# Mixer orders, one embedding stage, layernorms inside the stages, and identity matmuls in TensorE's pauses

### Which function is being tuned?

```python
h = tok(x)                                  # patches @ W.T + b
h = jnp.concatenate([h, txt], axis=1)
h = h + L0_attn(_layernorm(h))              # channel_scale from |x|.max over batch and tokens, and |qkv_weight|.max
h = h + L0_ffn(_layernorm(h))               # 8 routed (top 2) + 2 shared SwiGLU experts
h = h + L1_attn(_layernorm(h))              # "mixer", below
h = h + L1_ffn(_layernorm(h))               # layernorm, attention, layernorm, 8 GELU experts (top 2)

# L1_attn, the mixer
z = silu(causal_conv(x @ W_in, conv_w))     # values k, scores s, queries q
p_w = clip(softplus(scale * s + bias) * exp(log_tw), 1e-4, 5000)
phi = k_scaled / (1.0 + abs(k_scaled)) * theta
re, im = k * p_w * cos(phi), k * p_w * sin(phi)
s_re, s_im = cumsum(re) / cumsum(p_w), cumsum(im) / cumsum(p_w)
out = s * conj(q), weighted                 # match
out_n = out * silu(x @ W_gate); rmsnorm(out_n) * w
y_val, y_gate = split(out_n @ W_readout)
return (y_val * sigmoid(y_gate)) @ W_out
```

### Which lines change?

Layernorm is no stage of its own any more: a class `Norm` holds its parts for each engine, and attention, experts and the mixer start with them. The first layernorm and the weight maximum of the smoothing move into embed, which normalises only the core's own tokens, takes sizes of all others on ScalarE (Abs), and halves them by pairwise maxima; embed's loads come chunk by chunk, and the expert weights are issued in attention. `keep_busy` makes TensorE repeat a matmul of the identity (read as bfloat16, 128 x 128 by 256 columns) into bank 7, a fixed number of times. In the mixer, gates, convolutions, spreads, tanh and output products change place and bank, ScalarE takes the absolute value that GpSimd made of two operations, and VectorE's refinement is spread over the loop. Some ScalarE function tables are loaded by hand.

```diff
+    def keep_busy(self, pe, count):
+        unit = self.ident[:, :].bitcast(BF16)
+        for _ in range(count):
+            pe.matmul(self.PS[:, 7, 0:256], unit[:, 0:128], unit[:, :], start=True, stop=True)
...
 def embed: sync
+                sp.dma_start(k.ident[:, :], a["c_ident"]).then_inc(unit_in, 16)
...
-                sp.dma_start(xp[:, :, :], a["patches"].rearrange("(c p) n -> p c n", p=128)).then_inc(patches_in, 16)
-                sp.dma_start(wp[:, :, :], a["tokWT"].rearrange("(c p) n -> p c n", p=128)).then_inc(patches_in, 16)
+                for c in range(KC):
+                    rows = slice(c * 128, (c + 1) * 128)
+                    sp.dma_start(xp[:, c, :], a["patches"][rows, :]).then_inc(chunk_in[c], 16)
+                    sp.dma_start(wp[:, c, :], a["tokWT"][rows, :]).then_inc(chunk_in[c], 16)
...
+                loads(sp)
                 sp.wait_ge(ev, 1)
...
-                loads(sp)
 def embed: vector
-                    for x in tiles:
-                        v.tensor_scalar(tok[0:p, x, :], tok[0:p, x, :], mv[0:p, x, 0:1], rs[0:p, x:x + 1],
-                                        ALU.subtract, ALU.mult).then_inc(normed, 1)
-                    v.wait_ge(normed, tiles[-1] + 1)
-                    v.tensor_reduce(am[0:p, g, :], tok[0:p, cols, :].rearrange("p t d -> p d t"), X, ALU.max,
-                                    apply_absolute_value=True).then_inc(am_ready, 1)
+                def largest(g):
+                    n = groups[g][1] - groups[g][0]
+                    v.wait_ge(normed[g], n)
+                    while n > 1:
+                        h = n // 2
+                        ins = v.tensor_tensor(size_of(g, slice(0, h)), size_of(g, slice(0, h)), size_of(g, slice(n - h, n)), ALU.max)
+                        n -= h
...
+                spread_of(TEXT0)
+                scale_of(TEXT0, 0)
+                spread_of(TEXT1)
+                scale_of(TEXT1, 1)
+                largest(TEXT0)
+                spread_of(IMAGE)
+                scale_of(IMAGE, 2)
+                spread_of(OWN)
+                v.wait_ge(aw.w_in, 16 * len(aw.loads))
+                v.tensor_reduce(k.wmax[:, 0:1], aw.w0[:, :], X, ALU.max, apply_absolute_value=True)
+                scale_of(OWN, 3)
+                for t in range(NTILE):
+                    v.tensor_scalar(xt[:, t, :], row_of(NST + t), mv[0:TP, NST + t, 0:1], rs[0:TP, NST + t:NST + t + 1],
+                                    ALU.subtract, ALU.mult).then_inc(xt_ready, 1)
+                largest(TEXT1)
+                v.tensor_reduce(k.wmax[0:D1, 1:2], aw.w1[0:D1, :], X, ALU.max, apply_absolute_value=True)
+                largest(IMAGE)
 def embed: tensor
+                k.keep_busy(pe, 30)
+                for c in range(KC):
+                    pe.wait_ge(chunk_in[c], 32)
+                    for m in range(NPT):
+                        pe.matmul(k.PS[:, m, 0:D], xp[:, c, m * 128:(m + 1) * 128], wp[:, c, :], start=(c == 0), stop=False)
 def embed: scalar
+                def sizes(g):
+                    for x in range(lo, hi):
+                        act.activation(size_of(g, slice(x - lo, x - lo + 1))[:, 0, :], tok[0:p, x, :], ACT.Abs,
+                                       scale=rs[0:p, x:x + 1], bias=nb[0:p, x:x + 1]).then_inc(normed[g], 1)
...
 class Norm, which has the streams of the old layernorm as methods
+    def tensor(self, pe):
+        for j in range(NTILE):
+            pe.wait_ge(self.xt_ready, j + 1)
+            pe.transpose(k.PS[:, 0, j * TP:(j + 1) * TP], self.xt[:, j, 0:128], k.ident[0:TP, 0:TP])
+            ins = pe.transpose(k.PS[0:D1, 1, j * TP:(j + 1) * TP], self.xt[:, j, 128:D], k.ident[0:TP, 0:TP])
+        ins.then_inc(self.turned, 1)
+        k.keep_busy(pe, 8)
+        self.done(pe)
...
 def attention: tensor
+                if inner:
+                    k.keep_busy(pe, 52)
+                    inner.tensor(pe)
+                else:
+                    k.keep_busy(pe, 36)
                 ready(pe)
 def experts: tensor (the mixer's begins in the same way)
+                k.keep_busy(pe, 28)
+                norm.tensor(pe)
                 router.logits(pe)
...
 def memory_mixer: banks
-        GB = (4, 5, 4, 5, 4, 0, 1, 5, 4, 0, 1, 5)
+        GB = (4, 5, 4, 5, 4, 0, 1, 5, 4, 6, 7, 6)
-        WB, RT, RO, SS, RB, OB = 2, 3, (0, 4), 7, 2, (4, 5)
+        WB, RT, RO, SS, RB, OB = 2, 3, (0, 4), 7, 2, (6, 3)
 def memory_mixer: tensor
-                    if n == 0:
+                    if n < 2:
                         pe.wait_ge(s["z_taken"], NZ)
-                        pe.wait_ge(s["g_ready"], 2 * NKC)
+                        pe.wait_ge(s["g_ready"], (7, 9)[n])
...
-                        pe.wait_ge(s["kept"], 3 * NKC)
+                        pe.wait_ge(s["run_v"], 2 * NKC)
...
+                conv(10)
+                conv(11)
                 spread(0, 0)
                 spread(0, 1)
-                for m in (10, 11, 12):
-                    conv(m)
-                for g in (5, 6, 7, 8):
-                    gate(g)
+                conv(12)
+                gate(5)
+                gate(6)
                 spread(1, 0)
-                for g in (9, 10, 11):
-                    gate(g)
+                gate(7)
+                gate(8)
+                gate(9)
+                gate(10)
                 spread(1, 1)
+                gate(11)
                 for c in range(NKC):
+                    if c + 2 < NKC:
+                        spread(c + 2, 0)
                     readout(c, 0)
...
+                k.keep_busy(pe, 24)
                 for c in range(NKC):
                     for q in range(3):
                         out_product(c, q)
 def memory_mixer: scalar, from the sines on
                 magnitude(0)
                 silu(7)
                 silu(8)
-                trig(1)
                 for g in (3, 4, 5, 6):
                     gate(g)
-                silu(9)
-                silu(10)
+                trig(1)
                 magnitude(1)
...
                     keep(c, 1)
+                    if c == LAST:
+                        tanh(0)
                     keep(c, 2)
 program
-            embed(k, a, first_loads, mw)
-            layernorm(k, "ln1_", k.H)
-            attention(k, "at1_", k.H, aw, smooth=True, pool_work=first_low)
-            layernorm(k, "ln2_", k.H)
-            experts(k, "ex1_", cw, NE + 2, eb, True, True, sync_more=mw.load_part, pool_more=mw.scale)
-        layernorm(k, "ln3_", k.H)
+            embed(k, a, first_loads, mw, aw)
+            attention(k, "at1_", k.H, aw, smooth=True, sync_work=expert_loads, pool_work=first_low)
+            experts(k, "ex1_", cw, NE + 2, eb, True, True, k.H, sync_more=mw.load_part, pool_more=mw.scale)
         memory_mixer(k, "mm_", mw)
...
-            layernorm(k, "ln4_", k.H, keep=k.Zr, loads=aw.load)
-            layernorm(k, "ln5_", k.Zr, gain=(a["ln1_g"], a["ln1_b"]))
-            attention(k, "at2_", k.Zr, aw, sync_work=second_loads, pool_work=second_low)
-            layernorm(k, "ln6_", k.Zr, gain=(a["ln2_g"], a["ln2_b"]), add=(k.H, k.Zr))
+            attention(k, "at2_", k.Zr, aw, sync_work=second_loads, pool_work=second_low, twice=(a["ln1_g"], a["ln1_b"]))
```

More of the change, by code:

```diff
@@ L84, in rows_of, with embed @@
         at += n
-def embed(k, a, loads, mw):
+def embed(k, a, loads, mw, aw):
     nc = k.nc
@@ L97, in embed @@
         tok = k.sb(ctx, "tok", [128, NST, D])
[L98 to L103, removed]
+        mag = k.sb(ctx, "em_mag", [128, NPT, D])
+        st = k.sb(ctx, "em_st", [128, NST + NTILE, 6])
+        mv = k.sb(ctx, "em_mv", [128, NST + NTILE, 2])
+        sd, rs, nb = (k.sb(ctx, "em_" + n, [128, NST + NTILE]) for n in ("sd", "rs", "nb"))
+        xt = k.sb(ctx, "em_xt", [TP, NTILE, D])
+        chunk_in = [k.sem(ctx, f"em_chunk_in{c}") for c in range(KC)]
         text_in = [k.sem(ctx, f"em_text_in{g}") for g in range(2)]
+        fixed_in = k.sem(ctx, "em_fixed_in")
+        unit_in = k.sem(ctx, "em_unit_in")
         consts = k.sem(ctx, "em_consts")
@@ L109, in embed, with row_of, size_of @@
         stats = k.sem(ctx, "em_stats")
[L110 to L113, removed]
+        aggr = [k.sem(ctx, f"em_aggr{g}") for g in range(4)]
+        sd_ready = [k.sem(ctx, f"em_sd_ready{g}") for g in range(4)]
+        rs_set = k.sem(ctx, "em_rs_set")
+        rs_ready = [k.sem(ctx, f"em_rs_ready{g}") for g in range(4)]
+        normed = [k.sem(ctx, f"em_normed{g}") for g in range(3)]
+        halved = k.sem(ctx, "em_halved")
         am_ready = k.sem(ctx, "em_am_ready")
         turned = k.sem(ctx, "em_turned")
+        xt_ready = k.sem(ctx, "em_xt_ready")
+        x_turned = k.sem(ctx, "em_x_turned")
         setup_scalar, setup_vector = mixer_setup(k, ctx, mw)
         cut = NTT // 2
-        groups = ((range(0, cut), TTP), (range(cut, NTT), TTP), (range(NTT, NST), 128))
+        TEXT0, TEXT1, IMAGE, OWN = range(4)
```

(195 more changed lines are left out.)

101 lines of the change are left out of this document (59 added, 42 removed).

### What does the profiler show before the change?

One profiled execution on the slowest core, in us unless ns is written; L12 is line 12 of the kernel. 1 busy time (PEld: TensorE's weight loads), 2 busy tenths in 40 slices (PEclk: granted clock), 3 DMA queues, 4 the chain that ended last, 5 costly groups with the idle time before them and its releaser, 6 DMA issues. The chain is left out here.

```text
span 532.6 us, 8228 instructions; the slowest of 8 cores (516.3 to 532.6 us)
## 1 busy us (share of the span) xinstructions
PE 440.3 (83%) x2929; PEld 333.4 (63%) x2929; DVE 296.7 (56%) x694; ACT 248.7 (47%) x499; POOL 176.6 (33%) x147
## 2 busy tenths in 40 slices
PE   0551799699999999999697599988759978999993
PEld 0430477567777777777364366658737766788883
DVE  3884383455554555555478876949227634544442
ACT  5012444444433444343365667675124526566661
POOL 3000790000554435698099300020006400046430
PEclk9985797689998999999699788998759956999998
DMA  7589300003697997600300000000049000447500
GB/s 191 143 218 288 74 0 2 1 1 108 147 327 236 308 267 179 164 2 2 119 0 1 0 0 2 1 0 1 15 118 266 3 2 7 104 105 156 157 2 21
DMA packets 26980, 49.77 MB, mean 93 GB/s; under 512 B 3931, under 2 KB 19908, under 8 KB 26076
## 3 DMA queue, kind: packets, MB, share of 16 engines
q1 hardware_dynamic: 26940, 49.26, 35.0%
HBM read 48.92 MB, written 0.29 MB: 92 GB/s over the span
## 5 line engine op out<-in xcount | busy, mean ns | idle before, releaser
L998 DVE TENSOR_TENSOR ex_lo<-PS,ex_hi 128x372 bf16<-128x372 f32 x108 | 58.9, 545 | 71.1 <-ACT ex_hi L964 70.6
L662 POOL TENSOR_TENSOR ex_ul<-ex_f 128x1536 bf16<-128x1536 f32 (+1 forms) x18 | 39.2, 2178 | 159.1 <-DMA ex_fd<-ex_down_dram 153.2
L925 PE MATMUL PS<-ex_fd,ex_hi 128*124 128x192 bf16 x324 | 80.9, 250 | 0.9 <-DVE ex_lo L998 0.9
L927 PE MATMUL PS<-ex_fd,ex_lo 128*124 128x192 bf16 x324 | 80.4, 248 | 0.0
L926 PE MATMUL PS<-ex_dl,ex_hi 128*124 128x192 bf16 x324 | 79.3, 245 | 0.0
L964 ACT ACTIVATE ex_hi<-PS 128x372 bf16<-128x372 f32 x108 | 51.9, 481 | 38.5 <-DVE PS L984 37.0
L907 PE MATMUL PS<-ex_xr,ex_f 128*128 128x372 bf16 x168 | 55.6, 331 | 0.0
L906 PE MATMUL PS<-ex_xh,ex_ul 128*128 128x372 bf16 x168 | 55.5, 331 | 0.0
L905 PE MATMUL PS<-ex_xl,ex_f 128*128 128x372 bf16 x168 | 55.5, 331 | 0.0
L908 PE MATMUL PS<-ex_xr,ex_rl 128*128 128x372 bf16 x168 | 55.5, 330 | 0.0
L904 PE MATMUL PS<-ex_xh,ex_f 128*128 128x372 bf16 x168 | 55.4, 330 | 0.1
(11 more groups left out here) (260 smaller groups left out, 906.2 us busy)
## 6 DMA issues: line engine op xcount, KB each, us to landing
ex_f<-ex_up_dram SPq DMA_DIRECT2D x28, 384.0 KB, 8.0
ex_fd<-ex_down_dram SPq DMA_DIRECT2D x18, 576.0 KB, 9.6
ex_f<-ex_up_dram SPq DMA_DIRECT2D x10, 768.0 KB, 6.3
ex_f<-ex_up_dram SPq DMA_DIRECT2D x16, 192.0 KB, 5.8
mm_wr<-mm_wr_dram SPq DMA_DIRECT2D x1, 2304.0 KB, 14.7
mm_wi<-mm_wi_dram SPq DMA_DIRECT2D x2, 1024.0 KB, 12.6
at_w<-at_w_dram SPq DMA_DIRECT2D x4, 480.0 KB, 4.5
tok<-txt_dram SPq DMA_DIRECT2D x2, 924.0 KB, 11.3
```

Of the source, the lines that this page charges most:

```text
L662: po.tensor_tensor(self.ul[:, h, :], self.f0[:, h, :], self.high(self.f0, h, every), ALU.subtract)
L925: pe.matmul(y, hi[:, c % NB, t], dh, start=(c == 0 and j != 1), stop=False)
L927: ins = pe.matmul(y, lo[:, c % NB, t], dh, start=False, stop=(c == IC - 1 and j != 0))
L998: v.tensor_tensor(lo[:, c % NB, :], up_bank(n), hi[:, c % NB, :], ALU.subtract).then_inc(lo_ready, 1)
```

### What were the times without the change?

| | before |
|---|---|
| median of 3 runs | 538.62 us (535.73 to 540.7) |
| profiled execution | 534.4 us |
| its span, slowest core | 532.6 us |
| spans of the 8 cores | 516.3 to 532.6 us |
| granted TensorE clock, mean of that core | 0.879 |
| PE busy | 440.3 us (83%) |
| DVE, ACT, POOL busy | 296.7, 248.7, 176.6 us |
| DMA, mean | 93 GB/s |

### What was expected?

TensorE was taken to bound the expert stages but mostly stand still where the change acts. Embedding 9 + borders 5 + clock 10 + mixer 5 = 29 us, from 538.6 to about 509 us, range 496 to 522.

### What happened to the run time?

New time over old: 0.9452, so faster.

| | before | after |
|---|---|---|
| median of 10 runs | 533.97 us (530.92 to 540.7) | 504.68 us (500.9 to 508.52) |
| ratio | | 0.9452, 95% interval 0.9408 to 0.9495 |
| profiled execution | 534.4 us | 500.9 us |
| its span, slowest core | 532.6 us | 499.1 us |
| spans of the 8 cores | 516.3 to 532.6 us | 492.3 to 499.1 us |

What follows compares the result with a forecast made beforehand.

Steps and rivals of the forecast that it cites:

- The mixer: Mixer: new orders aim at waits of 5.4 us for the gates and 4.0 us for the first output product; 5 us gained.
- VectorE is nearly as busy as TensorE there, so I count half: Mixer: reason for counting only half of the 5.4 and 4.0 us waits, 5 us.
- The clock: Stage starts after pauses: identity matmuls lift the granted clock before real work; 10 us over six starts.
- Embedding: Embedding: expert loads move to attention, first layernorm and weight maximum into embedding's slack; 9 of 11.4 us gained.
- The borders: Other layernorms, 24.8 us of TensorE waits: the serial chain stays, only the stage borders go; 5 us gained.
- 1 us at each of five: Other layernorms: estimated gain for each border removed, 5 us in all.
- The way to a slower kernel: Fixed-count identity matmuls at half speed outlast layernorms: 11 us before second attention, 6 elsewhere; 543 us; slower by over 1%: 0.03.

### Why was the prediction right on the total, and where its terms missed?

The prediction was 509 us from 538.6, that is 29 us or 5.5% less; measured were 504.68 us, ratio 0.9452, against a before of 533.97 in the ten runs, so 29 us. The total was met, but partly by luck, as its terms missed in opposite directions: the mixer brought 12.4 us where 5 was counted, the other three terms together 15 where 24 was counted.

**The mixer, predicted 5 us, is the main cause: 12.4 us.** With the old mixer put back in the changed kernel the ratio rose from 0.9452 to 0.9684. The step that failed was "VectorE is nearly as busy as TensorE there, so I count half": it priced only the two waits of PE that the wait list named, 5.4 us for the gates and 4.0 us for the output products. The reading was wrong for the readouts, where VectorE was busy 7.3 us of 10 and TensorE 9.4. The largest gain, 6.8 us of the total, was in that stretch, where PE looked 93 to 95% busy. There the loop ran over both engines: readout, spread, weighting, match, gating, next readout. VectorE's weighting waited up to 2.6 us a round, 7.4 us in all, for four selector matmuls that stood behind the readout in TensorE's order. Only 0.5 us a round showed up as PE's wait. A round took 7.7 us at the full clock and 9.3 to 9.4 with a spell at 1.2 GHz in it; in the changed kernel it takes 7.2 or less, nearly always at the full clock. By this, about half of the 7.7 us that the readouts gained between the two kernels is the shorter round and half the clock (an estimate: four rounds of 7.7 and two of 6.4 us, as they are without such spells, make 43.7 us, against 47.6 measured and 39.9 after). Moving just those matmuls, sixteen in all, back behind the readouts in the changed kernel made the readouts 49.2 us instead of 39.9 and the kernel 6.8 us slower. The lists of before held it:

```profile
DVE mm_zw L1510 <- PE PS L1241: 7.4, 4, 2.6
```

```profile
308.92 4.02 PE L1267 MATMUL PS<-mm_f,mm_wr 64*128 64x372 f32 x24
...
316.65 5.60 PE L1267 MATMUL PS<-mm_f,mm_wr 64*128 64x372 f32 x24 [0.53 <-DVE mm_f L1555]
...
325.96 5.71 PE L1267 MATMUL PS<-mm_f,mm_wr 64*128 64x372 f32 x24 [0.53 <-DVE mm_f L1555]
```

```profile
315.00:325.00 10.00, 9.47 (x61) 6.86 (x60) 7.30 (x12) 6.48 (x12) 0.00 (x0) 0.83 0.01 2
325.00:335.00 10.00, 9.32 (x56) 6.63 (x56) 7.29 (x10) 6.08 (x11) 0.00 (x0) 0.83 0.01 2
```

The first is VectorE's wait for the spread in the readouts; the next three are the readouts of three chunks, 7.7 and 9.3 us apart; the last two show PE's 9.5 and 9.3 us of busy in 10, but at a clock of 0.83. A busy share near 1 at such a clock is not an engine at its limit.

**The clock, predicted 10 us over six starts, was 6.3.** Without the identity matmuls the ratio was 0.9571. The mechanism was right: a pair of attention matmuls starts at 1.58 us without them and at 0.83 with them, and the two attentions, 40.4 and 40.5 us without, take 35.9 to 38.4 and 37.2 to 38.4 in the four kernels measured here that have them. The step that failed was to take a gain at each start. At the four borders with the layernorms inside, the stretches are 8.8, 6.2, 10.3, 9.4 us without and 8.0, 6.5, 10.5, 9.2 with them: what the router's or first matmuls gain is paid by the identity matmuls, which run 3.2 us for the 28 and 5.8 for the 52 ahead of the transposes. The gain lies behind the starts, where a high clock lasts: in the attentions, and with 47.0 against 44.1 us in the mixer's first part. The identity matmuls can't cure the spells at half clock that the mixer makes by its own waits: with the mixer as it was, its readouts took 48.9 us in spite of them.

**Embedding, predicted 9 us, was 6.4** (56.3 to 50.0 us to the first attention matmul; 50.3 without identity matmuls). The mechanism held: in the medians of the cores the removed parts were 3.1 us of idle before the first layernorm (4.3 in the core that the prediction read, the slowest), 4.9 of layernorm and 2.2 for the weight maximum, 10.2 in all. What was under-sized was the work they turned into: VectorE's last maximum ends at 44.0 us where it ended at 41.0, and from there the scaling and the first matmul take 6.0 us where they took 5.0. So about 4 us of the removed 10.2 came back; the prediction had 11.4 removed and 2.4 coming back. With the expert loads issued in embedding again the first attention matmul came 2.3 us later; on the total, 0.9507 against 0.9452 with overlapping intervals, it is unclear.

**The borders, predicted 5 us, were about 2**: with no identity matmuls in the way, the four are 0.2, 0.4, 0.4 and 1.1 us shorter than before. Taking out a border leaves the chain of statistics, root, reciprocal and scaling, and that is nearly all of the stretch. "1 us at each of five" had no row behind it, and the wait of 24.8 us that it read for these layernorms holds 7.5 us of the first one. At the second attention part of the gain was lost to a load: its projection weights are now issued within the stage, and in the changed kernel the first matmul came 0.9 us after its input was ready (median of the cores, up to 1.9), as the last of these weights landed only then; before, it came 0.3 us after.

12.4 + 6.3 + 6.4 + 2.0 = 27 us, of 29 measured; the rest is within the intervals. The first two are differences of whole kernels, the others of stretches in one profiled execution of each kernel.

**The way to a slower kernel** was that a fixed count of identity matmuls at half speed would take 11 us ahead of the second attention, and outlast the layernorm. (Its 543 us does not add up either: 538.6, less 9, plus 12 is 542.) It did not come: the 52 took 5.84 us, as the clock had not fallen at that border:

```profile
356.10 5.84 PE L61 MATMUL PS<-ident 128*128 128x256 bf16 x52 [1.41 <-PEq L1314]
...
364.32 0.86 PE L624 MATMUL PS<-x,at_w 128*128 128x372 f32 x2 [0.87 <-DMA at_p<-at_proj_dram]
```

A trace of it was seen all the same. With the expert loads back in embedding, the 36 ahead of the first attention took 6.87 us in one core and held its first matmul back by 1.2 us, by 0.6 on average.

The Trainium skill, "TensorE: Matmul & The Clock Gate", section "HAM oscillation — how this bites in real kernels", tells of a loop whose bursts of matmuls alternate with waits for DMA, so that the clock goes down again and again, and advises to change the loop's structure. The traces agree, with waits on VectorE in the place of DMA: with the spread behind the readout the readouts had 11.9 us at 1.2 GHz (median of the cores) in spite of all identity matmuls, and with it ahead and no identity matmuls at all 1.7 us.

### What carries over to other kernels?

Where one engine looks 95% busy, read its granted clock and the wait list of its partner before calling it the limit: a loop over two engines hides as small waits on the one and large ones on the other, and a low clock inflates the busy time. Look for the small producer that stands behind a large burst in program order, and issue it ahead; here it was sixteen matmuls, and moving them was worth as much as 258 identity matmuls (6.8 and 6.3 us, within each other's intervals). Use those for pauses that can't be ordered away, in a count that ends before the work is ready at either clock, and expect their gain in the stage behind, not at the border.

### What did the runs show of the hardware that was not expected?

A pause costs more than itself: in the readouts of before PE's own wait was 0.5 us a round, and in core 3 two of the rounds had a spell at 1.2 GHz that made them 1.6 to 1.7 us longer. Summed over a core's span, the granted clock was at half (1.2 GHz) for 107 us before, 96 without identity matmuls, 70 with the mixer as it was, 65 with the spread late, and 48 in the changed kernel (medians of the 8 cores).

The clock also stood at 0.81 for some 15 us, with TensorE busy and no pause behind it, and then came back to 1.00 under the same work. The changed kernel, core 1, in the first experts and in the output products:

```profile
100.00:140.00 40.00, 40.00 (x326) 30.32 (x325) 23.45 (x58) 16.36 (x34) 8.11 (x4) 1.00 0.49 131
146.00:161.00 15.00, 15.00 (x102) 10.68 (x101) 6.76 (x14) 5.29 (x11) 7.57 (x4) 0.81 0.85 250
165.00:230.00 65.00, 65.00 (x531) 49.41 (x530) 34.49 (x70) 26.95 (x56) 40.55 (x38) 1.00 0.63 168
...
341.00:356.00 15.00, 13.69 (x70) 13.35 (x68) 6.34 (x12) 2.12 (x4) 0.00 (x0) 0.81 0.00 0
```

In the output products every core of every kernel here has it, for 4.7 to 15.1 us. In the first experts it comes and goes: in the changed kernel cores 0 to 3 have it, before cores 2 and 3, without identity matmuls none; so in this stage it can make a difference between traces that no edit made. The Trainium skill, "TensorE: Matmul & The Clock Gate", Part 1, tells of a current limit that takes a die to 13/16 of the clock once three of its cores run dense matmuls, and that holds while the load lasts. The level agrees, 0.81; the length does not: here it ended after 15 us, and 65 us at 1.00 with PE busy all the time followed.
